# Mixture of experts inside a four-layer kernel: a loop on VectorE replaced by one unrolled program over four engines

**Trace summary.** The page is one execution under the profiler, slowest core; times in us unless marked ns, Lnnn a source line. Parts: engine busy times, 40 slices in busy tenths (PEclk is TensorE's granted clock), DMA queues, the critical chain, the costliest instruction groups (busy, mean ns, idle before and its releaser), DMA issues. The chain is left out here.

```text
span 2020.9 us, 26533 instructions
## 1 busy us (share of the span) xinstructions
PE 1544.7 (76%) x8509; PEld 986.1 (49%) x8509; DVE 1386.5 (69%) x3453; ACT 952.5 (47%) x1506; POOL 731.8 (36%) x847
## 2 busy tenths in 40 slices
PE   5375757548999999857553999999999578699990
PEld 2243433325666666544221555555554366577770
DVE  4567676656777777535886888777786365488884
ACT  3232323212566665621001467677767434477772
POOL 1122222224455553400315211222200346488875
PEclk9687868765999999957775799999999679799995
DMA  7500000003222222000003544444441001344424
GB/s 229 184 0 0 0 0 0 1 23 99 67 70 70 66 67 74 16 1 13 0 0 78 128 120 120 120 120 122 118 97 39 22 26 60 105 129 127 137 69 125
DMA packets 96200, 143.61 MB, mean 71 GB/s; under 512 B 31147, under 2 KB 59956, under 8 KB 91969
## 3 DMA queue, kind: packets, MB, share of 16 engines
q1 hardware_dynamic: 91088, 133.66, 23.8%
q0 software_dynamic: 4992, 8.48, 1.3%
HBM read 103.73 MB, written 57.48 MB: 80 GB/s over the span
## 5 line engine op out<-in xcount | busy, mean ns | idle before, releaser
L1010 DVE TENSOR_REDUCE ctx_nm<-ctx_s 128x1 f32<-128x512 f32 x512 | 329.1, 679 | 93.0 <-PE ctx_s L1286 92.2
L1122 ACT ACTIVATE ctx_probs<-ctx_st 128x1024 f32<-128x1024 f32 x256 | 254.2, 1022 | 111.0 <-PE ctx_st L1302 106.6
L1010 DVE TENSOR_REDUCE rope_nm<-rope_s 128x1 f32<-128x128 f32 (+3 forms) x512 | 230.2, 480 | 89.1 <-PE rope_s L1289 86.7
L1122 ACT ACTIVATE rope_probs<-rope_st 128x1024 f32<-128x1024 f32 (+1 forms) x256 | 172.2, 702 | 141.3 <-PE rope_st L1302 140.4
L1286 PE MATMUL ctx_s<-ctx_kst,ctx_qst 96*128 96x512 f32 x512 | 219.7, 468 | 17.5 <-DMA ctx_kst<-ctx_contexts 9.0
L1286 PE MATMUL rope_s<-rope_kst,rope_qst 96*128 96x128 f32 (+3 forms) x512 | 186.1, 396 | 4.2 <-DVE rope_nm L1010 3.3
L1302 PE MATMUL ctx_st<-ctx_qst,ctx_kst 98*128 98x512 f32 x512 | 163.0, 401 | 2.3 <-ACT ctx_probs L1122 2.3
L1286 PEld LDWEIGHTS ctx_s<-ctx_kst,ctx_qst 96*128 96x128 f32 x512 | 100.0, 196 | 131.1 <-DVE ctx_nm L1010 54.0
L875 POOL TENSOR_SCALAR_AFFINE_SELECT rope_probs<-rope_probs 128x256 f32<-128x256 f32 x256 | 98.3, 409 | 172.7 <-ACT rope_probs L1122 172.2
L1302 PE MATMUL rope_st<-rope_qst,rope_kst 98*128 98x512 f32 (+3 forms) x512 | 141.9, 361 | 3.9 <-ACT rope_probs L1122 3.9
L2241 DVE TENSOR_TENSOR sw_hf<-sw_silu,sw_u 128x512 f32<-128x512 f32 x124 | 84.6, 682 | 77.5 <-ACT sw_silu L2011 49.9
(11 more groups left out here) (372 smaller groups left out, 3326.6 us busy)
## 6 DMA issues: line engine op xcount, KB each, us to landing
sw_raw<-in_L_ffn_all SPq DMA_DIRECT2D x24, 768.0 KB
sw_xs<-in_pad SPq DMA_DIRECT2D x65, 260.0 KB, 8.5
rope_halves<-rope_qk SPq DMA_DIRECT2D x24, 512.0 KB, 4.6
ctx_halves<-ctx_qk SPq DMA_DIRECT2D x24, 512.0 KB, 6.1
ctx_qst<-ctx_contexts SPq DMA_DIRECT2D x32, 384.0 KB
ctx_kst<-ctx_contexts SPq DMA_DIRECT2D x32, 384.0 KB
rope_qst<-rope_halves SPq DMA_DIRECT2D x32, 192.0 KB
rope_kst<-rope_halves SPq DMA_DIRECT2D x32, 192.0 KB
```

The costliest lines, as they stand in the source:

```text
L1010: nc.vector.tensor_reduce(nm[:, g, j * T + t:j * T + t + 1], bank("s", b, n)[:, 0:keys], AXX, ALU.max, negate=True).then_inc(s_used, 1)
L1122: nc.scalar.activation(probs[n // GH % 2][:, n % GH, u * units[0]:u * units[0] + units[u]], st_bank[u][:, 0:units[u]], ACT.Exp, scale=SCAL ...
```

**Old kernel.**

| what | time |
|---|---|
| median of 3 runs | 2016.62 us (2016.34 to 2018.84) |
| the profiled execution: own time, span | 2022.97 us, 2020.9 us |
| first copy of Y in the layer to first copy in its loop | 878.60 to 929.56 us |
| its loop, to the first operation of the next attention | 929.56 to 1080.30 us |
| VectorE busy from 940 to 980 us, 980 to 1020 us | 36.25 us, 33.23 us of 40 |
| TensorE busy in the same stretches, granted clock | 21.58 us at 0.82, 23.89 us at 0.71 |
| ScalarE, GpSimd busy in each of them | 1.15 us, 9.1 us |
| one gate step on 256 elements a partition, the logit add on 32 | 0.42 us, 0.19 us |
| moments of one batch on VectorE: four BATCH_NORM_STATS2, four aggregates, one add | 0.86, 0.38, 0.17 us |
| first load of the experts issued, first product with them | 929.30 us, 933.07 us |

**Computes.**

```python
x1 = _layer_norm(x + attn_out, ln1_w, ln1_b)
gates = jax.nn.softmax(x1 @ gate_w.T + gate_b, axis=-1)
_, top_idx = jax.lax.top_k(gates, TOP_K)            # TOP_K = 2 of NE = 8
top_gates = jnp.take_along_axis(gates, top_idx, axis=-1)
expert_outputs = jnp.einsum('bsd,efd->bsef', x1, expert_w) + expert_b[None, None]
sel = jnp.take_along_axis(expert_outputs, top_idx[..., None], axis=2)
moe_out = jnp.sum(sel * top_gates[..., None], axis=2)
return _layer_norm(x1 + moe_out, ln2_w, ln2_b)
...
x = x + _layernorm(_L0_ffn_ref(_layernorm(x, axis=-1), ...), axis=-1)
```

**Change tried.** Gates and experts become one straight program without loops, in rounds: round b holds the products of batch b, GpSimd's sums of batch b-1, its gain and shift for b-2, and the residual of b-3. VectorE adds experts 0 to 4 of a tile; ScalarE weights experts 5 to 7 into SBUF (`aw`) and GpSimd adds these three and the sum of VectorE. The gates are worked out for two batches at a time, in steps placed between the additions. The expert bias is split into three bfloat16 parts on three rows of a tile of zeros, and a product with a tile of ones adds it into the same PSUM banks. The normalisations' application moves to ScalarE. The weights are loaded by a block of their own ahead of the attention.

```diff
--- before.py
+++ after.py
-def mixture_layer(nc, X, Y, ident, w, consts):
+def mixture_weights(nc, ctx, w, consts):
+    sb = lambda name, shape: ctx.enter_context(nc.sbuf_tensor("mo_" + name, shape, F32))
+    loaded = ctx.enter_context(nc.semaphore("mo_loaded"))
+    we, gw, gb, order, gain, shift = sb("we", [P, NE * D]), sb("gw", [P, NE]), sb("gb", [P, NE]), sb("order", [P, NE]), sb("gain", [P, D]), sb("shift", [P, D])
+    loads = [(we, w["expertT"]), (gw, w["gateT"]), (gb, w["gate_b"]), (order, consts["order"]), (gain, w["ln2_w"]), (shift, w["ln2_b"])]
+    with nc.Block() as block:
+        @block.sync
+        def _(sp):
+            for dst, src in loads:
+                sp.dma_start(dst[:], src).then_inc(loaded, 16)
+    return we, gw, gb, order, gain, shift, loaded, len(loads)
+def mixture_layer(nc, X, Y, ident, weights, w, consts):
+    DX = 5
+    AX = NE - DX
+    GB = 2
+    GT = GB * T
+    SLOTS = T * DX
+    BANKS = 3
+    STATS, AGGR, EPS_SLOT, OFFSETS = 10, 12, 14, 19
+    STATS2, AGGR2, EPS2, OFFSETS2, RESIDUAL = 15, 17, 19, 2, 18
+    LOGITS, GATES = 14, 3
...
-        gate_tokens(nc, Y, ident, w, consts, gates, "mg_", values=YT)
...
+        pb = [ctx.enter_context(nc.psum_tensor(f"mo_pb{k}", [P, NE * D], F32)) for k in range(BANKS)]
+        within = lambda b: 0 <= b < B
+        tile = lambda ap, t: ap[:, t * P:(t + 1) * P]
+        turned = lambda c: pb[BANKS - 1][:, 0:S] if c == 1 else side[:]
+        rounds = range(B + 3)
...
+            sp.dma_start(eb[:], w["expert_b"]).then_inc(eb_loaded, 16)
...
+            def turn(c):
+                if c >= 2:
+                    pe.wait_ge(xT_ready, c)
+                for t in range(T):
+                    last = nc.tensor.transpose(tile(turned(c), t), Y[:, c * T + t, :], ident[:])
+                last.then_inc(xT_ps, 1)
+            def logits(c):
+                pe.wait_ge(xT_ready, c + 1)
+                if c == 0:
+                    pe.wait_ge(mix_loaded, 16 * n_loads)
+                if c >= GB:
+                    pe.wait_ge(shifted, c // GB)
+                for t in range(T):
+                    k = (c % GB * T + t) * NE
+                    last = nc.tensor.matmul(lp[:, k:k + NE], tile(xT[:, c], t), gw[:], start=True, stop=True)
+                last.then_inc(lp_ready, 1)
+            def experts(b, t):
+                n = b * T + t
+                if n >= BANKS:
+                    pe.wait_ge(added, n - BANKS + 1)
+                    pe.wait_ge(weighted, n - BANKS + 1)
+                for k in range(2):
+                    cols = slice(k * 512, (k + 1) * 512)
+                    nc.tensor.matmul(pb[n % BANKS][:, cols], tile(xT[:, b], t), we[:, cols], start=True, stop=False)
+                if n == 0:
+                    pe.wait_ge(ones_ready, 1)
+                    pe.wait_ge(eb_ready, 1)
+                for k in range(2):
+                    cols = slice(k * 512, (k + 1) * 512)
+                    last = nc.tensor.matmul(pb[n % BANKS][:, cols], ones[:], eb3[:, cols], start=False, stop=True)
+                last.then_inc(ex_ps, 1)
+            turn(0)
+            turn(1)
+            logits(0)
+            logits(1)
+            for b in range(B):
+                ahead = b % GB == 0 and b + GB < B
+                for t in range(T):
+                    experts(b, t)
+                    if ahead and t == 0:
+                        turn(b + 2)
+                    if ahead and t == 1:
+                        logits(b + 2)
+                        turn(b + 3)
+                    if ahead and t == 2:
+                        logits(b + 3)
...
+            def add_weighted(a):
+                pool.wait_ge(weighted, (a + 1) * T)
+                ch.sync()
+                ch.do(nc.gpsimd.tensor_tensor(q[:], aw[a % 2][:, 0], aw[a % 2][:, 1], ALU.add))
+                ch.sync()
+                ch.do(nc.gpsimd.tensor_tensor(q[:], q[:], aw[a % 2][:, 2], ALU.add))
+                ch.sync()
+                pool.wait_ge(added, (a + 1) * T)
+                if a >= 2:
+                    pool.wait_ge(n1_ready, a - 1)
+                nc.gpsimd.tensor_tensor(z[a % 2][:], q[:], acc[a % 2][:], ALU.add).then_inc(z_ready, 1)
+            def affine(a):
+                pool.wait_ge(n1_ready, a + 1)
+                ch.do(nc.gpsimd.tensor_tensor(n1[a % 2][:], n1[a % 2][:], bc(gain[:], T), ALU.mult))
+                ch.sync()
+                nc.gpsimd.tensor_tensor(n1[a % 2][:], n1[a % 2][:], bc(shift[:], T), ALU.add).then_inc(y_ready, 1)
+            nc.gpsimd.memset(ones[:], 1.0).then_inc(ones_ready, 1)
+            for b in rounds:
+                if within(b - 1):
+                    add_weighted(b - 1)
+                if within(b - 2):
+                    affine(b - 2)
+                if within(b - 1):
+                    inverse_root(b - 1)
+                if within(b - 2):
+                    inverse_root2(b - 2)
...
+            def split_bias():
+                dve.wait_ge(eb_loaded, 16)
+                ch.do(nc.vector.tensor_copy(eb3[:], eb[:]))
+                ch.sync()
+                ch.do(nc.vector.tensor_tensor(ebr[64:128, :], eb[64:128, :], eb3[64:128, :], ALU.subtract))
+                ch.sync()
+                ch.do(nc.vector.tensor_copy(eb3[64:128, :], ebr[64:128, :]))
+                ch.sync()
+                ch.do(nc.vector.tensor_tensor(ebr[96:128, :], ebr[96:128, :], eb3[96:128, :], ALU.subtract))
+                ch.sync()
+                nc.vector.tensor_copy(eb3[96:128, :], ebr[96:128, :]).then_inc(eb_ready, 1)
+            def gate(G, i):
...
+            def add_expert(n, e):
+                b, t = n // T, n % T
+                mine = acc[b % 2][:, t, :]
+                if e == 0:
+                    dve.wait_ge(ex_ps, n + 1)
+                    if t == 0 and b % GB == 0:
+                        dve.wait_ge(gates_ready, b // GB + 1)
+                    if t == 0 and b >= 2:
+                        dve.wait_ge(z_ready, b - 1)
+                else:
+                    dve.wait_ge(dve_steps, tile_step[n])
+                if e == DX - 1:
+                    dve.wait_ge(weighted, n + 1)
+                last = nc.vector.scalar_tensor_tensor(mine, pb[n % BANKS][:, e * D:(e + 1) * D], gates[:, n, e:e + 1],
+                                                      mine if e else Y[:, n, :], ALU.mult, ALU.add)
+                if e == DX - 1:
+                    last.then_inc(added, 1)
+                else:
+                    ch.do(last)
+                tile_step[n] = ch.n
+            def moments(a, k):
+                if k == 0:
+                    dve.wait_ge(z_ready, a + 1)
+                    for t in range(T):
+                        last = nc.vector.bn_stats(stats[:, t, :], z[a % 2][:, t, :])
+                    ch.do(last)
...
+            def residual(a):
+                dve.wait_ge(n2_ready, a + 1)
+                x = X[:, a * T:(a + 1) * T, :]
+                nc.vector.tensor_tensor(x, x, n2[:], ALU.add).then_inc(done, 1)
+            split_bias()
+            dve.wait_ge(mix_loaded, 16 * n_loads)
+            for i in range(1, 20):
+                gate(0, i)
+            for b in rounds:
+                for s in range(SLOTS):
+                    n, k = b * T + s // DX, s % DX
+                    own, e = (n, k // 2) if k % 2 else (n - 1, k // 2 + 2)
+                    if 0 <= own < B * T:
+                        add_expert(own, e)
+                    for i in (1, 2, 3):
+                        if b % GB == 0 and b + GB < B and s == LOGITS + 2 * (i - 1):
+                            gate(b // GB + 1, i)
+                    if b % GB == 1 and b + 1 < B and 0 <= s - GATES < 16:
+                        gate((b + 1) // GB, s - GATES + 4)
+                    if within(b - 1):
+                        for i, slot in enumerate((STATS, AGGR, EPS_SLOT)):
+                            if s == slot:
+                                moments(b - 1, i)
+                        if s == OFFSETS:
+                            offsets(b - 1)
+                    if within(b - 2):
+                        for i, slot in enumerate((STATS2, AGGR2, EPS2)):
+                            if s == slot:
+                                moments2(b - 2, i)
+                    if within(b - 3):
+                        if s == OFFSETS2:
+                            offsets2(b - 3)
+                        if s == RESIDUAL:
+                            residual(b - 3)
...
+            def keep_turned(c):
+                act.wait_ge(xT_ps, c + 1)
+                nc.scalar.activation(xT[:, c], turned(c), ACT.Copy).then_inc(xT_ready, 1)
+            def weigh(b, t):
+                n = b * T + t
+                act.wait_ge(ex_ps, n + 1)
+                if t == 0:
+                    act.wait_ge(gates_ready, b // GB + 1)
+                    if b >= 2:
+                        act.wait_ge(z_ready, b - 1)
+                for k in range(AX):
+                    e = DX + k
```

(107 more changed lines are left out.)

65 lines of the change are left out of this document (47 added, 18 removed).

**After the run.** New time over old: 0.9739, so faster.

The changed kernel takes 1964.67 us (median of 4 runs, 1959.83 to 1969.18) against 2016.77 us beside it: a ratio of 0.9739 (0.9712 to 0.9767). The profiled execution took 1969.18 us, its span is 1967.4 us. The forecast was 1951 us, with a range of 1934 to 1973.

The account below looks back on a forecast made before the run. VectorE bounds the old loop; after the change TensorE and VectorE are nearly level at 13 us a batch, 105 for eight. With 13 ahead and 16 behind, 134 against 202 saves 68, less 3: 1951 us, range 1934 to 1973.

Parts of the forecast that it names:

- the likeliest case: Whole kernel: 1951 us, the layer taking 134 us against 202, which saves 68, with about 3 given back; faster 0.95.
- the head: Start of the layer: bias load, its split and the first gate group stand ahead of the batches, about 13 us.
- the drain: End of the layer: the last batch drains one engine after the other, about 16 us.
- the earlier block of the weights: Before the attention: loading the weights earlier, in a block of its own, gives back about 3 us.
- VectorE's own work: Per batch: additions 5.5 us, moments, offsets and residual about 4.0, gate in pieces about 2.5, together 12 us.
- operations held up by GpSimd: VectorE operations reading SBUF only meet a busy GpSimd, 0.59 us against 0.34 for a tensor_scalar; 2 us added.
- level sums to the time of a batch: Batches: TensorE at 12 to 16 us and VectorE are nearly level, so 13 us a batch, 105 for eight.
- the two bias products a tile: TensorE, per batch: they add up to half of the 9.49 us that 16 passes for four tiles take.
- TensorE's waits for ScalarE's copies: TensorE, per batch: waits for ScalarE's copies are included in its sum of 12 to 16 us.
- The division of the additions: Loop: VectorE keeps five additions of eight, 20 x 0.27 = 5.5 us per batch.
- The case that would have ended slower: TensorE stays at half clock, stopped each round by in-order waits: 24 us a batch, 221, about 2037 us; slower 0.03.

**Why the kernel became faster, and by less than the likeliest case.**

**The main cause of the gain is that VectorE does less in the loop while the batches overlap.** The loop of products, additions, normalisations and residual took 150.7 us in the kernel before (us, busy time and count of PE, PEld, DVE, ACT, POOL, granted clock, DMA share, GB/s):

```profile
929.56:1080.30 150.74, 74.47 (x128) 30.02 (x128) 121.21 (x480) 4.54 (x8) 36.38 (x33) 0.72 0.02 4
```

VectorE was busy 121.2 of them, and of the rest it stood 15.3 for products and 4.8 for GpSimd's gain and shift. In the changed program with every gate worked out ahead of the rounds, the same work took 100.0 us, with VectorE busy 78.6: 42.6 us less work, and 8.1 less standing. Without the overlap the work taken from VectorE gains nothing. With the batches one after the other, the same operations on the same engines took 192.2 us, with VectorE busy 76, and the whole kernel was slower than before, by 1.16% (the kernel before took two batches together in each iteration). With the overlap kept, but seven of eight additions and both normalisations on VectorE, they took 119.8, with VectorE busy 105.2. So 31 of the 51 us stand with most of the work back on VectorE, but at most 15 of these are less standing; the other 16 are VectorE's busy time, still shorter by 32 additions and by calls of the normalisations that GpSimd holds up less. The remaining 20 come with the rest of the work taken from VectorE, 26.6 us.

**The second part is the bias and the head, the time up to the first addition.** With the gates ahead in both, the head took 29.4 us instead of 51.0: the product with ones replaces the turning of the gates, their product and its additions to Y, which stood there from 907 to 928 us. As a product in the rounds it costs 3.8 us, measured by leaving it out. Its split takes 4.6 us of VectorE in the head, and the gate's first step waits for the end of it, 2.5 us behind the logits. Against these 72 us, the gate moved into the rounds gave 17 back: the layer took 146.3 us with it and 129.4 without. That makes the 55 us by which the layer became shorter, and less 3 us for the block of the weights the 52 us of the whole kernel. The rest of the program differed by up to 12 us between executions, so the agreement to 1 us is chance.

**The forecast's direction, head, drain and block were right.** The head was put at 13 us and took 13.2; the drain, from the last addition to the next attention, at 16, and took 17.7; the earlier block of the weights at 3: VectorE now stands 4.57 us before the attention ahead of this layer instead of 1.44. The additions took what the trace of the kernel before gave, 0.34 us each and 0.27 from start to start.

**VectorE's own work was put too high.** The forecast gave it 12 us a batch and 2 for operations held up by GpSimd. It was busy 85.1 us in the rounds, 10.6 a batch. About 14 us of the whole are excess, an estimate from the mean times of its groups: the second normalisation's offsets on 4 elements took 1.22 us instead of 0.16, five of the gate's steps 0.4 to 0.8 on average instead of 0.22. These offsets wait for a result of GpSimd, which goes on to its next pass at once, so they start just behind that pass each time (937.23 and 937.17 us). With GpSimd's gain and shift left out, VectorE's busy time fell by 4.2 us and the rounds by 9.1.

The Trainium skill, "SBUF — State Buffer", section "Who interferes with whom", says that a VectorE instruction with two SBUF inputs contends with a GpSimd instruction that reads SBUF, that one with at most one SBUF input does not, outside the modes that use both ports, which tensor_scalar can enter, and that whoever issues first gets the shared ports for its whole instruction. The trace agrees: the additions, which read PSUM and one tile of SBUF, keep 0.34 us, GpSimd's passes keep 1.27, the offsets, issued just behind a pass, end with it (938.45 and 938.43 us), and where VectorE applied the normalisations, tensor_scalar calls issued just behind a pass took 0.78 us instead of 0.34.

**The step that failed is the one from level sums to the time of a batch: two engines with nearly equal work, so 13 us a batch and 105 for eight.** The rounds took 115.4 us, 14.4 a batch. The sums were level, and both lower than forecast: TensorE was busy 11.0 us a batch and VectorE 10.6. (Of TensorE's terms the two bias products a tile, put at up to 4.7 us a batch, took 1.6 of its busy time, as the kernel without them shows.) The forecast named TensorE's waits for ScalarE's copies, but added them to a sum for TensorE and then compared sums, so it had no time in which VectorE stands; VectorE stood 30.3 us in the rounds, 22.0 of them for products. In time the two engines took turns: in rounds 0, 2 and 4, in which TensorE turns two batches and makes their logits, TensorE set the pace, with 16 to 18 us a round, and VectorE stood 21 of its 22.0 us there; in rounds 1, 3 and 5 VectorE did, with 12 to 14. Round by round the busier of the two adds up to 102.0 us, and with TensorE's stops for the copies to 112.8. Three banks ahead did not level the rounds; whether more would, was not tried.

The copy of a turned batch stood behind the weighting of a tile in ScalarE's order; TensorE stood behind that copy, 10.8 us in six stops. Behind five of the six its next four passes were slow, in one of these cases at a clock that had been low before the stop already: after a stop of 1.52 us they took 3.08 us instead of 1.88, at a granted clock of 0.59, so mostly at 1.2 GHz and not at 2.4. Behind one stop, of 1.46 us, they kept 1.88. With the copy put ahead of the weighting alone, VectorE's wait fell to 9.5 us and TensorE's stops to 3.4, the granted clock in the rounds rose from 0.89 to 0.96, TensorE was busy 9.6 us less with the same operations, the rounds took 98.1 us and the layer 129.1. That one order was worth more than the 10 us by which the rounds were longer than forecast.

**That the time fell within the range is in part luck.** VectorE's work was put too high and its standing at nothing, and the two errors partly cancel. Nor does 13 us follow from the forecast's own terms: 12 and 2 for VectorE make 14, 112 for eight batches, and 8 x 13 is 104.

**The division of the additions, with which the forecast began, carried nothing as the kernel stands.** With seven additions on VectorE and one expert on ScalarE the layer took 143.7 us against 146.3 with five: VectorE was busy 8.6 us longer in the rounds and waited 15.5 us less for products. Only with the copy first did five beat seven, 129.1 to 136.4.

**The case that would have ended slower** (half clock throughout, 24 us a batch) needed TensorE to stop every round. It stopped in three of eight, and the granted clock was 0.89 over the rounds. The sum of that case is off by little: 221 us against 202, with 3 for the block, gives 2039 us and not 2037.

The Trainium skill, "Perfetto Trace Analysis", section "Optimization Strategy", says that regimes with different busiest engines may be improved by interleaving them. Here interleaving gate and additions cost 17 us, and with the copies first it came out even: 129.1 us against 129.4 with the gates ahead. The traces point to a reason, which no run tested apart: with the gates in the rounds VectorE stood 29.1 us of the layer instead of 38.3, but was busy 100.0 us instead of 91.1, as its gate steps came in four groups of 64 elements at 0.22 us or more, and not in one of 256 at 0.42.

**What to carry to other kernels.**

When two engines have nearly the same total, forecast round by round, add up the larger of the two in each round and not the larger of the totals, and add the stops of the one that sets the pace: 112.8 us here by the measured parts (with the low clock behind the stops in them), where the rounds took 115.4 and the larger total was 87.7. Buffers three tiles deep did not level whole rounds here. When work is placed into a pipeline, look at each engine's order for a short step that another engine stands behind, and put that step first: with one swapped copy of 0.6 us the rounds became 17 us shorter here. Overlap the batches before dividing the work over more engines: one batch at a time, the divided work was slower than the kernel before, which took two together.

**What the runs showed of the hardware.**

An operation of VectorE on 4 elements a partition took 1.22 us when it was issued behind a pass of GpSimd, and 0.16 us alone; an addition of 128 elements with one operand in PSUM took 0.34 us in both cases. A tensor_scalar from SBUF to SBUF on 128 elements went from 0.34 to 0.78 us where GpSimd began two passes as its four calls started, and to 0.41 where these two passes were gone. Of the five stops of TensorE of about 1.5 us behind a copy, four were followed by slow passes: four passes took 2.76 to 3.58 us, and behind the fifth 1.88. Before one of the four the clock was low already. After the stop of 1.52 us the turning and the passes lost 1.65 us, as much again as the stop. Less work on a stalled engine bought little: 64 products left out took 12.7 us from TensorE's busy time and shortened the rounds by 3.8.
